# Cosine attention: where VectorE normalises the small network's rows within a group of four batches

## The chip, the cores and the metric

The kernel runs on the eight cores of one Trainium2 chip. Each core runs the same program on its own copy of the inputs, and the cores do not talk to each other. The metric is the device time of the slowest core in microseconds (us). Engines: PE is TensorE, with its weight loads listed apart as PEld; DVE is VectorE; ACT is ScalarE; POOL is GpSimd; SP is SyncE, which only issues DMAs here.

## The reference

The whole is a stack of four gated layers on x (64 batches of 128 rows of 128). The change lies in layer 1's cross attention, whose heads compare normalised queries and keys and use no softmax, so that K and V can be multiplied first. Cut to what matters:

```python
def _L1_xattn_ref(Q, K, V, ...):          # Q = layernorm(x); K = V = ctx_1024 (77 rows a batch)
    Qn, Kn, Vn = (_layernorm(t, ln1_g, ln1_b) for t in (Q, K, V))
    q, k, v = (_split_heads(t) for t in (Qn @ wq, Kn @ wk, Vn @ wv))   # 16 heads of 64
    qn, kn = _l2norm(q), _l2norm(k)       # x / max(sqrt(sum of squares), 1e-12)
    attn = einsum('bhqd,bhkd->bhqk', qn, kn)
    out = einsum('bhqk,bhkd->bhqd', attn, v).reshape(B, Nq, 1024)
    x = Q + out @ wo + bo
    xn = _layernorm(x, ln2_g, ln2_b)      # the rows that the change moves
    h = gelu(xn @ w1 + b1)                # the small network, 128 -> 512 -> 128
    return x + h @ w2 + b2
# in reference(): x = x + tanh(g_xattn[1]) * _L1_xattn_ref(_layernorm(x), ctx_1024, ctx_1024, ...)
```

## The kernel before, in words

The program is eight stages one after the other: attn0, ffn0, xattn1 (this one, class `CosineAttention`), ffn1, attn2, ffn2, attn3, ffn3. A later stage needs a maximum over all of x, so up to and with ffn1 every core works on all 64 batches: 16 groups of T = 4 batches. The order is written out by hand: each engine has one instruction queue, filled by its own function (`pe`, `act`, `pool`, `dve`), whose `body` is called once a group and loops over the batches b = 0 to 3. Engines meet through semaphores only.

In step b every engine prepares the batch after it (`ahead`) and finishes batch b. PE projects the keys of `ahead` (lines 1595 to 1597), attends batch b - 1 (1643), multiplies V and K (`key_value`, 1609), projects the values, takes the product through Wo (`through_wo`, 1624), projects the queries, and turns batch b's queries (`turn_queries`, 1633). ACT squares the keys and copies them (1735, 1744), copies the 64 x 64 matrices (1767), and takes square roots of the sums of squares (`norms`, 1755). DVE sums the squares (1932), bounds the root from below (1935), inverts it (1939), scales the values by the keys' inverse norms (`values`, 1947) and copies the matrix (1955). POOL multiplies the queries by their inverse norms (`unit_queries`, 1863), which waits for the second count of `invq`, the reciprocal of line 1939.

The small network of the group before is woven in between. In b = 0 DVE adds bias and residual and takes the rows' moments (`sums`, 1962 to 1973); POOL makes the inverse deviation of them (`rstd2`, 1855 and 1857), which it queues ahead of that step's `unit_queries`. In b = 1 DVE normalises the rows (`norm_sums`, 1980, four instructions, one a batch), PE transposes them (`mlp` step 0, 1653) ahead of `through_wo`, ACT copies the result out of PSUM (1774), and PE multiplies by w1 in four pieces (`mlp` steps 1 to 4, 1661), each of which ACT empties (1778). GELU (1782), the second matrix (1668) and the residual follow in b = 3. The stretch shown in the rows is one such passage from b = 0 to b = 1, in the middle of the stage.

Two waits matter. PE's step 0 (1653) waits for `xn2`, which the last of `norm_sums` counts up. ACT's copy (1774) stands in its queue behind the keys' root of the same step (1755), which waits for DVE's keys' sum (1932).

Of the kernel before, what the change touches and what calls it, by code (L numbers as in the profile page):

```python
# [27 lines left out]
P = 128  # L28
S = 77
T = 4  # L30
# [17 lines left out]
def wait(eng, sem, value):  # L48

    if value > 0:  # L50
        eng.wait_ge(sem, value)
# [39 lines left out]
class Core:  # L91
# [115 lines left out]
    def pause(k, dve):  # L207

        dve.memset(k.paused[:], 0.0)
# [9 lines left out]
    def ln_stats(k, dve, g, N):  # L219

        for t in range(T):
            last = dve.bn_stats(k.stats[g.u][:, t, :], g.tile(k.x, t))
        last.then_inc(k.s_stats, 1)
        dve.wait_ge(k.s_stats, N + 1)
        k.pause(dve)
        for t in range(T):
            last = dve.bn_aggr(k.mom[g.u][:, t, :], k.stats[g.u][:, t, :])  # L227
        last.then_inc(k.s_mom, 1)
# [1259 lines left out]
class CosineAttention:  # L1488
# [392 lines left out]
    def dve(f, dve):  # L1881
        k, s = f.k, f.s
        L0 = k.ln_first(f.stage)

        def moments(g):
            N, u = g.n, g.u
            k.ln_stats(dve, g, L0 + N)
            dve.wait_ge(f.ctx_in[u], 16 * (g.it + 1))
            for t in range(T):
                last = dve.bn_stats(f.cstats[u][:, t, :], f.cx[u][:, t, :])  # L1890
            last.then_inc(s["cstats"], 1)
            dve.wait_ge(s["cstats"], N + 1)
            k.pause(dve)
            for t in range(T):
                last = dve.bn_aggr(f.cmom[u][:, t, :], f.cstats[u][:, t, :])
            last.then_inc(s["cmom"], 1)

        def inputs(g):
            N, u = g.n, g.u
            k.ln_apply(dve, g, L0 + N, f.Q)  # L1900
            dve.wait_ge(k.s_xn, L0 + N + 1)
            dve.wait_ge(s["r2"], N + 1)
            wait(dve, k.s_xT, k.ln_first(f.stage) + N)
            for t in range(T):
                last = dve.tensor_scalar(f.Q2[:, t, :], f.Q[u][:, t, :], f.r2[u][:, t:t + 1], None, ALU.mult)
            last.then_inc(s["q2"], 1)
            dve.wait_ge(s["crstd"], N + 1)
            wait(dve, s["cT"], N)
            for t in range(T):
                last = dve.tensor_scalar(f.cn[:, t, :], f.cx[u][:, t, :], f.cmom[u][:, t, 0:1], f.crstd[u][:, t:t + 1],  # L1910
                                         ALU.subtract, ALU.mult)
            last.then_inc(s["cn"], 1)

        def parts(g, what):

            at = 4 * g.n + (1 if what == "c" else 3)
            if what == "c":
                dve.wait_ge(s["cnT"], g.n + 1)
                whole, (high, low) = f.cnT[g.u], f.c_parts[g.u]
            else:  # L1920
                dve.wait_ge(s["QnT"], g.n + 1)
                whole, (high, low) = f.QnT[g.u], f.q_parts[g.u]
            dve.tensor_copy(high, whole).then_inc(s["parts"], 1)
            dve.wait_ge(s["parts"], at + 1)
            dve.tensor_tensor(low, whole, high, ALU.subtract).then_inc(s["parts"], 1)  # L1925

        def inverse_norms(g, b, what):

            m = g.n * T + b
            j, n, e = (0, S, "k") if what == "k" else (1, P, "q")  # L1930
            dve.wait_ge(s["sq" + e], m + 1)
            dve.tensor_reduce(f.ss[j][0:n], f.sq[j][0:n].rearrange("p (h d) -> p h d", h=HEADS), AX,  # L1932
                              ALU.add).then_inc(s["ss" + e], 1)
            dve.wait_ge(s["n" + e], m + 1)
            dve.tensor_scalar(f.norm[j][0:n], f.norm[j][0:n], 1e-12, None, ALU.max).then_inc(s["inv" + e], 1)
            dve.wait_ge(s["inv" + e], 2 * m + 1)
            if what == "q":
                wait(dve, s["qn"], m)
            dve.reciprocal(f.inv[j][0:n], f.norm[j][0:n]).then_inc(s["inv" + e], 1)  # L1939

        def values(g, b):

            m = g.n * T + b
            dve.wait_ge(s["v"], m + 1)
            dve.wait_ge(s["invk"], 2 * m + 2)
            wait(dve, s["at"], m - 1)
            dve.tensor_tensor(f.vs[b % 2].rearrange("p (h d) -> p h d", h=HEADS),
                              f.slot(2, S).rearrange("p (h d) -> p h d", h=HEADS),
                              f.inv[0][0:S].unsqueeze(2).broadcast_to([S, HEADS, f.hd]), ALU.mult).then_inc(s["vs"], 1)

        def copy_matrix(g, b):
            m = g.n * T + b
            dve.wait_ge(s["mm"], m + 1)
            wait(dve, s["out"], m)
            dve.tensor_copy(f.ms.rearrange("p a b -> p (a b)"), f.slot(0)).then_inc(s["ms"], 1)

        def sums(g):

            N = g.n
            dve.wait_ge(s["out"], (N + 1) * T)  # L1960
            wait(dve, s["fin"], N)
            dve.tensor_tensor(f.x2a, k.bank(f.O).rearrange("p (t d) -> p t d", t=T),
                              f.bo[:].unsqueeze(1).broadcast_to([P, T, P]), ALU.add).then_inc(s["x2"], 1)
            dve.wait_ge(s["x2"], 2 * N + 1)
            dve.tensor_tensor(f.x2, f.x2a, f.Q[g.u], ALU.add).then_inc(s["x2"], 1)
            dve.wait_ge(s["x2"], 2 * N + 2)
            for t in range(T):
                last = dve.bn_stats(f.stats2[:, t, :], f.x2[:, t, :])
            last.then_inc(s["stats2"], 1)
            dve.wait_ge(s["stats2"], N + 1)  # L1970
            k.pause(dve)
            for t in range(T):
                last = dve.bn_aggr(f.mom2[:, t, :], f.stats2[:, t, :])
            last.then_inc(s["mom2"], 1)

        def norm_sums(g):
            N = g.n
            dve.wait_ge(s["rstd2"], N + 1)
            for t in range(T):
                last = dve.tensor_scalar(f.xn2[:, t, :], f.x2[:, t, :], f.mom2[:, t, 0:1], f.rstd2[:, t:t + 1],  # L1980
                                         ALU.subtract, ALU.mult)
            last.then_inc(s["xn2"], 1)

        def residual(g, last=False):

            N = g.n
            dve.wait_ge(s["y"], N + 1)
            dve.scalar_tensor_tensor(out=f.x2a, in0=f.x2, scalar=k.tanh_g[:, 1:2],
                                     in1=f.b2[:].unsqueeze(1).broadcast_to([P, T, P]), op0=ALU.mult,
                                     op1=ALU.add).then_inc(s["gated"], 1)  # L1990
            dve.wait_ge(s["gated"], 2 * N + 1)
            dve.tensor_tensor(f.x2, f.x2a, k.bank(f.MISC).rearrange("p (t d) -> p t d", t=T), ALU.add).then_inc(s["gated"], 1)
            dve.wait_ge(s["gated"], 2 * N + 2)
            dve.tensor_tensor(g.tiles(k.x), g.tiles(k.x), f.x2, ALU.add).then_inc(s["fin"], 1)
            if last:
                dve.wait_ge(s["fin"], N + 1)
                dve.sem_inc(k.s_stage, 1)

        def body(g, has_prev, has_next):
            for b in range(T):  # L2000
                ahead = (g, b + 1) if b < T - 1 else (g.next(), 0)
                more = b < T - 1 or has_next
                if b == 1 and has_prev:
                    norm_sums(g.prev())
                if more:
                    inverse_norms(*ahead, "k")
                    values(*ahead)
                copy_matrix(g, b)
                if b == 0 and has_prev:
                    sums(g.prev())  # L2010
                if b == 1 and has_next:
                    inputs(g.next())
                if b == 2 and has_next:
                    parts(g.next(), "c")
                if more:
                    inverse_norms(*ahead, "q")
                if b == 2 and has_next:
                    parts(g.next(), "q")
                if b == 3 and k.two_ahead(g):
                    moments(g.next().next())  # L2020
                if b == 3 and has_prev:
                    residual(g.prev())
# [11 lines left out]
        dve.wait_ge(k.s_prep, k.prepared(f.stage))  # L2034
        parts(k.first(f.stage), "c")
        parts(k.first(f.stage), "q")
        inverse_norms(k.first(f.stage), 0, "k")
        values(k.first(f.stage), 0)
        inverse_norms(k.first(f.stage), 0, "q")
        k.over_groups(f.stage, body)  # L2040
        sums(k.last(f.stage))
        norm_sums(k.last(f.stage))
# [686 lines left out]
```

## Time and profile before

| | |
|---|---|
| median of 3 runs (lowest, highest) | 2178.33 us (2170.69, 2325.7) |
| the profiled execution | 2172.88 us |
| span of its slowest core, first to last instruction | 2171.0 us |
| spans of the eight cores | 2157.3 to 2171.0 us |
| this stage, about | 825 to 1610 us of the span |
| busy over the span: PE, PEld, DVE, ACT, POOL | 88%, 67%, 67%, 48%, 29% |

The span is 1.9 us shorter than the profiled execution's own time, which also holds what lies around the first and last instruction. Every core runs this stage with the same instructions.

### The profile page before, as it was taken

To read this page: it belongs to the slowest core of one execution; us is meant where nothing else is said; L and a number is where in the kernel's file an instruction comes from. 1 tells how busy PE (TensorE), PEld (TensorE's weight loads), DVE (VectorE), ACT (ScalarE), POOL (GpSimd) and SP (SyncE) were. 2 spreads that over 40 slices of the span, in tenths; PEclk is the share of its full clock that TensorE was granted. 3 is DMA by queue.
4 is the path that set the end of the run, shared out by engine and by line. 5 is a ranking of instruction groups with operands and counts; after the bars stand their busy time and mean duration, and the time that the engine had idled before them with its cause. 6 is when DMAs were issued, how large, how long until landed. Compare 5 with 4: busy or idle time off the path is not lost.

```text
span 2171.0 us, 48057 instructions; the slowest of 8 cores (2157.3 to 2171.0 us)
## 1 busy us (share of the span) xinstructions
PE 1907.7 (88%) x19508; PEld 1456.8 (67%) x19508; DVE 1460.4 (67%) x3669; ACT 1052.6 (48%) x1595; POOL 627.0 (29%) x650
## 2 busy tenths in 40 slices
PE   5999999789999988999999999999963858588599
PEld 3666666568888876777777777777742335365498
DVE  3777777566665647777777777777729668548444
ACT  2555555433434325666666666666631624314221
POOL 2122111135554542322222222323103016243100
PEclk9999999889999998999999999999975975575599
DMA  6000000053534410000000000000001000110100
GB/s 195 9 9 9 12 9 6 24 119 81 117 80 108 91 46 7 5 4 4 5 7 4 4 5 4 5 4 2 2 1 39 0 18 1 59 51 1 39 1 11
DMA packets 33026, 64.86 MB, mean 30 GB/s; under 512 B 5465, under 2 KB 11464, under 8 KB 32040
## 3 DMA queue, kind: packets, MB, share of 16 engines
q1 hardware_dynamic: 31712, 61.43, 11.5%
q8 instruction: 156, 2.56, 0.5%
q14 instruction: 62, 0.51, 0.1%
q10 hardware_dynamic: 1096, 0.37, 0.1%
HBM read 60.70 MB, written 1.08 MB: 28 GB/s over the span
## 4 chain that ended last, share of the span: by engine, by line
PE 45%; DVE 21%; ACT 8%; issue 5%; POOL 2%; DMA 1%; SPq 0%; DVEq 0%; POOLq 0%; ACTq 0%
PE psum L1237 6%; PE psum L1215 3%; PE psum L1217 3%; PE psum L1216 3%; PE psum L1661 3%; DVE sb_arena L1932 3%; PE psum L2377 3%; PE psum L1595 2%; PE psum L793 2%; DVE sb_arena L1980 2%; PE psum L1643 2%; PE psum L1597 2%; PE psum L1596 2%; PE psum L2096 2%; DVE sb_rounded L1925 1%
## 5 line engine op out<-in xcount | busy, mean ns | idle before, releaser
L1863 POOL TENSOR_TENSOR sb_arena<-sb_arena 128x1024 f32<-128x1024 f32 x64 | 122.5, 1915 | 486.4 <-DVE sb_arena L1939 486.4
L1316 POOL TENSOR_TENSOR sb_arena<-sb_arena 128x512 f32<-128x512 f32 x144 | 185.6, 1297 | 218.7 <-DVE sb_arena L1428 137.6
L1428 DVE TENSOR_TENSOR sb_arena<-sb_arena,psum 128x512 f32<-128x512 f32 x160 | 108.6, 685 | 170.1 <-PE psum L1217 118.9
L1291 ACT ACTIVATE sb_arena<-psum 128x512 f32<-128x512 f32 x160 | 95.7, 598 | 195.7 <-PE psum L1217 192.6
L1932 DVE TENSOR_REDUCE sb_arena<-sb_arena 77x16 f32<-77x1024 f32 (+1 forms) x128 | 154.6, 1208 | 50.7 <-ACT sb_arena L1739 30.9
L1595 PE MATMUL psum<-sb_rounded 128*77 128x512 f32 (+1 forms) x384 | 181.6, 473 | 5.6 <-DVE sb_rounded L1925 3.9
L1237 PEld LDWEIGHTS psum<-sb_f_down,sb_arena 128*128 128x128 f32 x1280 | 169.3, 195 | 18.3 <-POOL sb_arena L1316 6.3
L1237 PE MATMUL psum<-sb_f_down,sb_arena 128*128 128x128 f32 x1280 | 172.2, 279 | 2.7 <-POOL sb_arena L1316 2.5
L531 ACT ACTIVATE sb_arena<-psum 77x1024 f32<-77x1024 f32 x128 | 130.8, 1022 | 89.6 <-PE psum L418 89.6
L1596 PE MATMUL psum<-sb_rounded 128*77 128x512 f32 (+1 forms) x384 | 152.0, 396 | 0.0
L1597 PE MATMUL psum<-sb_rounded 128*77 128x512 f32 (+1 forms) x384 | 151.8, 395 | 0.0
L1215 PE MATMUL psum<-sb_rounded 128*128 128x512 f32 x320 | 142.0, 444 | 0.0
L233 POOL TENSOR_TENSOR sb_ln_ve<-sb_ln_mom,sb_eps 128x4 f32<-128x4 f32 x72 | 15.0, 209 | 426.9 <-DVE sb_ln_mom L227 426.9
L1643 PEld LDWEIGHTS psum<-sb_arena 128*128 128x128 f32 x1024 | 122.5, 191 | 16.2 <-issue 10.4
L1217 PE MATMUL psum<-sb_rounded 128*128 128x512 f32 x320 | 128.9, 403 | 0.0
L1643 PE MATMUL psum<-sb_arena 128*128 128x128 f32 x1024 | 126.1, 276 | 2.5 <-ACT sb_arena L1761 1.2
L1216 PE MATMUL psum<-sb_rounded 128*128 128x512 f32 x320 | 128.0, 400 | 0.0
L616 DVE TENSOR_REDUCE sb_arena<-psum 128x8 f32<-128x616 f32 x128 | 101.2, 791 | 30.9 <-PE psum L398 30.9
L249 PE MATMUL psum<-sb_ident,sb_arena 128*128 128x128 f32 x224 | 48.2, 354 | 80.3 <-DVE sb_arena L241 65.9
L241 DVE TENSOR_SCALAR sb_arena<-sb_x,sb_ln_mom,sb_ln_rstd 128x128 f32<-128x128 f32 x288 | 105.2, 450 | 18.3 <-POOL sb_ln_rstd L235 18.3
L398 PE MATMUL psum<-sb_arena 32*128 32x308 f32 x512 | 102.0, 473 | 6.1 <-DVE sb_arena L616 6.1
L1739 ACT ACTIVATE sb_arena<-psum 128x1024 f32<-128x1024 f32 x64 | 65.4, 1022 | 82.6 <-PE psum L1597 82.6
(284 smaller groups left out, 4528.8 us busy)
## 6 DMA issues: line engine op xcount, KB each, us to landing
sb_arena<-f_spread SPq DMA_DIRECT2D x32, 1024.0 KB
sb_arena<-f_spread SPq DMA_DIRECT2D x2, 2048.0 KB
sb_arena<-in_ctx_T_dram SPq DMA_DIRECT2D x20, 154.0 KB, 2.2
sb_arena<-in_ctx_tok_dram SPq DMA_DIRECT2D x16, 154.0 KB
sb_x<-in_x_dram SPq DMA_DIRECT2D x2, 1216.0 KB, 17.8
sb_x_wide<-in_f_w_dram SPq DMA_DIRECT2D x1, 2048.0 KB, 9.2
sb_arena<-in_f_w_dram SPq DMA_DIRECT2D x4, 512.0 KB, 7.0
sb_x<-in_x_dram SPq DMA_DIRECT2D x1, 1152.0 KB, 12.9
```

The source lines that it names most:

```text
L531: act.activation(a.pT[m % 2][:, 2 * hf:2 * hf + 2, :], k.psum[0:S, a.ST[2 * hf]:a.ST[2 * hf] + 2, :], ACT.Exp).then_inc(s["exp"], 1)
L1215: pe.matmul(out, high, f.xh[g.u], start=True, stop=False)
L1216: pe.matmul(out, high, f.xl[g.u], start=False, stop=False)
L1217: return pe.matmul(out, low, f.xh[g.u], start=False, stop=True)
L1237: last = pe.matmul(k.bank(f.Y)[:, t * P:(t + 1) * P], f.h[c % f.ring][:, t * P:(t + 1) * P], w.down[:, c, :], start=(c == 0 and t == 0), s ...
L1316: pool.tensor_tensor(f.h[c % f.ring], f.prod[c % 2], f.spread[g.u][:, c, :], ALU.mult).then_inc(s["h"], 1)
L1595: pe.matmul(bank, high[:, own], w_high[:, cols], start=True, stop=False)
L1596: pe.matmul(bank, high[:, own], w_low[:, cols], start=False, stop=False)
L1597: last = pe.matmul(bank, low[:, own], w_high[:, cols], start=False, stop=True)
L1643: last = pe.matmul(k.bank(f.O)[:, b * P:(b + 1) * P], f.qts[:, p, :], f.ms[:, p, :], start=(p == 0), stop=(p == f.pairs - 1))
L1863: pool.tensor_tensor(q, q, f.inv[1].unsqueeze(2).broadcast_to([P, HEADS, f.hd]), ALU.mult).then_inc(s["qn"], 1)
L1932: dve.tensor_reduce(f.ss[j][0:n], f.sq[j][0:n].rearrange("p (h d) -> p h d", h=HEADS), AX, ALU.add).then_inc(s["ss" + e], 1)
```

## The change

`inverse_norms` is split in two: `square_sums` (the sum over the squares) and `inverse_norms` (bound and reciprocal). The two halves still follow each other everywhere but in one place: in batch 0 of every group with a group before it, `norm_sums` of that group now stands between the queries' sum and their bound. It no longer opens batch 1. No other engine's code changes.

```diff
-        def inverse_norms(g, b, what):
+        def square_sums(g, b, what):
             ...
             dve.tensor_reduce(f.ss[j][0:n], f.sq[j][0:n].rearrange("p (h d) -> p h d", h=HEADS), AX,
                               ALU.add).then_inc(s["ss" + e], 1)
+
+        def inverse_norms(g, b, what):
+
+            m = g.n * T + b
+            j, n, e = (0, S, "k") if what == "k" else (1, P, "q")
             dve.wait_ge(s["n" + e], m + 1)
             dve.tensor_scalar(f.norm[j][0:n], f.norm[j][0:n], 1e-12, None, ALU.max).then_inc(s["inv" + e], 1)
...
             for b in range(T):
                 ahead = (g, b + 1) if b < T - 1 else (g.next(), 0)
                 more = b < T - 1 or has_next
-                if b == 1 and has_prev:
-                    norm_sums(g.prev())
                 if more:
+                    square_sums(*ahead, "k")
                     inverse_norms(*ahead, "k")
                     values(*ahead)
                 copy_matrix(g, b)
...
                 if b == 2 and has_next:
                     parts(g.next(), "c")
+                if more:
+                    square_sums(*ahead, "q")
+                if b == 0 and has_prev:
+                    norm_sums(g.prev())
                 if more:
                     inverse_norms(*ahead, "q")
```

DVE's queue at the end of batch 0 and the start of batch 1, before (the brackets name the semaphores waited for; 1932 is the sum of squares, of the queries on 128 rows and of the keys on 77, 1935 the bound, 1939 the reciprocal, 1980 `norm_sums`):

```order
L1932 TENSOR_REDUCE sb_arena<-sb_arena 128x16 [waits x1_sqq]
L1935 TENSOR_SCALAR sb_arena<-sb_arena 128x16 [waits x1_nq]
L1939 RECIPROCAL sb_arena<-sb_arena 128x16 [waits x1_qn,x1_invq]
L1980 TENSOR_SCALAR sb_arena<-sb_arena 128x128 [waits x1_rstd2]
L1980 TENSOR_SCALAR sb_arena<-sb_arena 128x128 x3
L1932 TENSOR_REDUCE sb_arena<-sb_arena 77x16 [waits x1_sqk]
L1935 TENSOR_SCALAR sb_arena<-sb_arena 77x16 [waits x1_nk]
L1939 RECIPROCAL sb_arena<-sb_arena 77x16 [waits x1_invk]
L1947 TENSOR_TENSOR sb_arena<-psum,sb_arena 77x1024 [waits x1_at,x1_invk,x1_v]
```

The same place now (line numbers after the split are higher: 1940 is the bound, 1944 the reciprocal, 1985 `norm_sums`, 1952 `values`):

```order
L1932 TENSOR_REDUCE sb_arena<-sb_arena 128x16 [waits x1_sqq]
L1985 TENSOR_SCALAR sb_arena<-sb_arena 128x128 [waits x1_rstd2]
L1985 TENSOR_SCALAR sb_arena<-sb_arena 128x128 x3
L1940 TENSOR_SCALAR sb_arena<-sb_arena 128x16 [waits x1_nq]
L1944 RECIPROCAL sb_arena<-sb_arena 128x16 [waits x1_qn,x1_invq]
L1932 TENSOR_REDUCE sb_arena<-sb_arena 77x16 [waits x1_sqk]
L1940 TENSOR_SCALAR sb_arena<-sb_arena 77x16 [waits x1_nk]
L1944 RECIPROCAL sb_arena<-sb_arena 77x16 [waits x1_invk]
L1952 TENSOR_TENSOR sb_arena<-psum,sb_arena 77x1024 [waits x1_at,x1_invk,x1_v]
```

The four instructions of `norm_sums`, with their wait for `x1_rstd2`, have moved ahead of two small instructions, the queries' bound and reciprocal. They are still behind the queries' sum and ahead of the keys' sum.

PE's queue at the place that waits for them is the same before and now (1597 ends the values' projection, 1653 is `mlp` step 0, 1624 `through_wo`, 1661 `mlp` step 1):

```order
L1597 MATMUL psum<-sb_rounded 77x512
L1653 MATMUL psum<-sb_ident,sb_arena 128x128 [waits x1_fin,x1_xn2]
L1653 MATMUL psum<-sb_ident,sb_arena 128x128 x3
L1624 MATMUL psum<-sb_x_wide,sb_arena 64x128 [waits x1_kc,x1_atb]
L1624 MATMUL psum<-sb_x_wide,sb_arena 64x128 x15
L1661 MATMUL psum<-sb_arena,sb_x_w 128x512 [waits x1_xT2s]
L1595 MATMUL psum<-sb_rounded 128x512 [waits x1_atb]
```

Nothing moved here; what the first 1653 waits for is counted up by the last row of `norm_sums` above.

## Rows read from the trace of the kernel before

**Rows 1.** The page, busy time of each engine: us, share of the span, instructions.

```profile
PE 1907.7 (88%) x19508; PEld 1456.8 (67%) x19508; DVE 1460.4 (67%) x3669; ACT 1052.6 (48%) x1595; POOL 627.0 (29%) x650
```

**Rows 2.** Busy time in a stretch of this stage, with granted clock and DMA.

```profile
core 6: us, PE busy (x) PEld busy (x) DVE busy (x) ACT busy (x) POOL busy (x), PEclk, DMA share, GB/s
900.00:1500.00 600.00, 575.53 (x5843) 438.56 (x5842) 460.93 (x1020) 390.31 (x518) 165.82 (x169) 1.00 0.02 4
```

**Rows 3.** Who waited for whom, 900 to 1580 us: total us, times, longest.

```profile
PE psum L1653 <- DVE sb_arena L1980: 14.1, 14, 1.1
...
PE psum L1661 <- ACT sb_arena L1774: 4.9, 14, 0.3
```

**Rows 4.** The chain that ended last, 1121 to 1129 us: start, length, what.

```profile
1123.72 2.64 DVE sb_arena L1980 x4
1126.36 1.14 DVE sb_arena L1932
```

**Rows 5.** DVE in order of time: start, length, line, idle before and releaser.

```profile
1121.79 1.19 DVE L1932 TENSOR_REDUCE sb_arena<-sb_arena 128x16 f32<-128x1024 f32 x1
1123.26 0.17 DVE L1935 TENSOR_SCALAR sb_arena<-sb_arena 128x16 f32<-128x16 f32 x1 [0.28 <-ACT sb_arena L1755]
1123.47 0.25 DVE L1939 RECIPROCAL sb_arena<-sb_arena 128x16 f32<-128x16 f32 x1
1123.64 2.73 DVE L1980 TENSOR_SCALAR sb_arena<-sb_arena 128x128 f32<-128x128 f32 x4
1126.29 1.20 DVE L1932 TENSOR_REDUCE sb_arena<-sb_arena 77x16 f32<-77x1024 f32 x1
...
1128.32 1.22 DVE L1947 TENSOR_TENSOR sb_arena<-psum,sb_arena 77x1024 f32<-77x1024 f32 x1
```

**Rows 6.** POOL in the same stretch.

```profile
1121.95 0.20 POOL L1855 TENSOR_TENSOR sb_arena<-sb_arena,sb_eps 128x4 f32<-128x4 f32 x1 [4.09 <-DVE sb_arena L1973]
1122.23 1.01 POOL L1857 TENSOR_TENSOR sb_arena<-sb_arena,sb_minus_half 128x4 f32<-128x4 f32 x1
1123.86 1.90 POOL L1863 TENSOR_TENSOR sb_arena<-sb_arena 128x1024 f32<-128x1024 f32 x1 [0.63 <-DVE sb_arena L1939]
```

**Rows 7.** norm_sums by its line: ns shortest/median/longest, in the stage, then at its end.

```profile
L1980 DVE TENSOR_SCALAR sb_arena<-sb_arena x56: 253/334/2046, 928.8 to 1566.0; 128x128 f32<-128x128 f32 x56
...
L1980 DVE TENSOR_SCALAR sb_arena<-sb_arena x4: 338/342/345, 1602.6 to 1603.3; 128x128 f32<-128x128 f32 x4
```

**Rows 8.** ACT in the same stretch.

```profile
1124.94 0.58 ACT L1767 ACTIVATE sb_arena<-psum 128x512 f32<-128x512 f32 x1
1127.52 0.22 ACT L1755 ACTIVATE sb_arena<-sb_arena 77x16 f32<-77x16 f32 x1 [2.00 <-DVE sb_arena L1932]
1127.64 0.76 ACT L1774 ACTIVATE sb_arena<-psum,sb_x_ln_b,sb_x_ln_g 128x512 f32<-128x512 f32 x1
```

**Rows 9.** PE in the same stretch.

```profile
1124.98 0.39 PE L1597 MATMUL psum<-sb_rounded 128*77 128x512 f32 x1
1126.42 0.66 PE L1653 MATMUL psum<-sb_ident,sb_arena 128*128 128x128 f32 x4 [1.05 <-DVE sb_arena L1980]
1127.01 1.10 PE L1624 MATMUL psum<-sb_x_wide,sb_arena 64*64 64x128 f32 x32
1128.46 1.12 PE L1661 MATMUL psum<-sb_arena,sb_x_w 128*128 128x512 f32 x2 [0.35 <-ACT sb_arena L1774]
...
1131.68 1.04 PE L1633 MATMUL psum<-sb_ident,sb_arena 128*128 128x128 f32 x8
```

**Rows 10.** A sum of squares on DVE beside POOL, one batch later.

```profile
1135.64 1.90 POOL L1863 TENSOR_TENSOR sb_arena<-sb_arena 128x1024 f32<-128x1024 f32 x1 [9.87 <-DVE sb_arena L1939]
...
1136.51 1.22 DVE L1932 TENSOR_REDUCE sb_arena<-sb_arena 77x16 f32<-77x1024 f32 x1 [1.02 <-ACT sb_arena L1735]
```

**Rows 11.** DVE in an earlier group, and PE in the first one that waits.

```profile
928.82 2.73 DVE L1980 TENSOR_SCALAR sb_arena<-sb_arena 128x128 f32<-128x128 f32 x4
...
882.60 0.66 PE L1653 MATMUL psum<-sb_ident,sb_arena 128*128 128x128 f32 x4 [0.84 <-DVE sb_arena L1980]
```

More of the change, by code:

```diff
@@ L2036, in dve @@
         parts(k.first(f.stage), "q")
+        square_sums(k.first(f.stage), 0, "k")
         inverse_norms(k.first(f.stage), 0, "k")
         values(k.first(f.stage), 0)
+        square_sums(k.first(f.stage), 0, "q")
         inverse_norms(k.first(f.stage), 0, "q")
```

## Prediction

> **What bounds the kernel now.** I read the page first: PE is busy 88% of the span [rows 1], so it is the engine whose idle time is worth something. The windows of this stage come next: 575.53 of 600 us busy at a granted clock of 1.00 [rows 2]. That leaves 24.47 us in 600. One group takes about 48.7 us: four groups lie between the starts of `norm_sums` at 928.82 and at 1123.64 [rows 5, 11], and 194.82 / 4 = 48.7. So PE idles 24.47 / 600 x 48.7 = 2.0 us a group, and no reordering that leaves PE's work alone can give more than that, as far as PE's modelled ends can be trusted. The list of waits says where most of it lies: 14 times, 14.1 us in all, PE waits for `norm_sums` before it transposes the rows (1653), and 14 times, 4.9 us in all, for ACT's copy of them before the first w1 piece (1661) [rows 3]. Together that is 1.36 us of the 2.0. The chain of work that ended last runs through the same place: `norm_sums` for 2.64 us, then the keys' sum of squares for 1.14 us [rows 4], then ACT. The end is therefore set here by DVE's order, and PE only follows.
>
> The timelines show why `norm_sums` is long. Its four instructions take 2.73 us in the stage, starting at 1123.64 [rows 5], but the four after the last group start from 1602.6 to 1603.3 at 338 to 345 ns each, which is 0.7 + 0.34 = 1.04 us, say 1.1 [rows 7]. One of them in the stage takes up to 2046 ns [rows 7]. What differs is POOL: `unit_queries` starts at 1123.86, 0.22 us after `norm_sums`, and ends at 1125.76 [rows 6]. The reciprocal just ahead of `norm_sums` in DVE's queue is what releases it. One DVE instruction thus appears to stand still until POOL is done.
>
> The Trainium skill, "SBUF — State Buffer", section "Who interferes with whom", has a rule for this: VectorE's tensor_scalar in a two-port mode and a GpSimd instruction share a port pair, and whoever starts second is blocked for the whole of the other. By that rule the sum below stands, since it frees the whole of the difference; were the length the instruction's own, the sum would be zero. The trace agrees with the rule so far as 2.73 us beside POOL against 1.1 us without it goes.
>
> **The change, part by part.** No instruction is added or removed. DVE's split of `inverse_norms` changes nothing outside batch 0 and costs nothing. In batch 0, of 15 groups (all but the first), `norm_sums` now comes right after the queries' sum and before their bound.
>
> Start of `norm_sums`: it needs POOL's `rstd2`, whose second half runs from 1122.23 for 1.01 us, to 1123.24 [rows 6]. DVE is free from 1121.79 + 1.19 = 1122.98 [rows 5]. So it starts at about 1123.27, which is when the bound started before (1123.26), and the 0.28 us in which DVE waited for the root [rows 5] are now spent waiting for POOL instead. Nothing is hidden there and nothing lost. The work on POOL is the same, ahead of `unit_queries` in its queue as before.
>
> Length: POOL's next instruction is `unit_queries`, which cannot start before the reciprocal that is now behind `norm_sums`. I take 1.1 us; the bounds are 1.04 and 2.73 [rows 5, 7]. It is nearest to the rows of the same instruction with POOL idle.
>
> The keys' sum after it: in the rows before, from the bound's start (1123.26) to the start of the keys' sum (1126.29) is 3.03 us [rows 5]. Now, from 1123.27: `norm_sums` 1.1 less an overlap of about 0.08 with the next instruction, then the bound and the reciprocal, 0.21 + 0.17 = 0.38 us by their starts in the same rows, together 1.40. The keys' sum starts at 1124.67, 1.6 us earlier. The squares that it needs were ready early enough: DVE had no wait there, and ACT was already past them at its copy at 1124.94 [rows 8], after which it needs nothing of DVE until 1755.
>
> ACT: the keys' root starts when the sum is done, 1124.67 + 1.23 = 1125.90, and its copy of the turned rows 0.12 us behind, at 1126.02 [rows 8]. PE's first w1 piece followed that copy's start by 0.82 us (1127.64 to 1128.46) [rows 8, 9], so ACT would allow it at 1126.84.
>
> PE: the rows are ready at 1124.37, but the values' projection ends with the matmul that starts at 1124.98 and takes 0.39 [rows 9]. Step 0 starts at about 1125.3. `through_wo` follows 0.59 us later as before, at 1125.9; ACT's matrix copy that it needs ends at 1125.52 [rows 8], in time but with only 0.4 us to spare. It takes 1.10 us [rows 9], so PE itself comes to the first w1 piece at 1127.0. PE is last, not ACT: 1128.46 - 1127.0 = 1.45 us earlier. This is the gain of a group: DVE gives 1.6, PE can use 1.45.
>
> What is late next. The queries' inverse norms come 0.21 + 0.17 us after `norm_sums`, so `unit_queries` starts at 1124.88 instead of 1123.86, and ends at 1126.78. PE needs its result at batch 1's `turn_queries`, at 1131.68 - 1.45 = 1130.2 [rows 9], 3.4 us later: no cost. But POOL now lies beside the keys' sum and, from 1126.15, beside their bound. The sum of squares doesn't mind, 1.22 us beside POOL one batch later [rows 10]. The keys' bound is a tensor_scalar like `norm_sums`, and may stand until 1126.78, between 0 and 0.63 us. I take the full 0.63, as the nearest row, `norm_sums` itself, stood until POOL ended. `values` then starts at about 1127.3 and ends at 1128.6, against 1129.54 before [rows 5]. PE needs it for the same `turn_queries` at 1130.2. The margin is 1.6 us, so this block costs PE nothing.
>
> From the first w1 piece on, all engines' work is the same chain as before. It shifts with PE, into the next group's batch 0, so that each group keeps its 1.45 us.
>
> **Sum.** 15 groups x 1.45 = 21.8 us. The first that waits has a shorter PE wait, 0.84 us against 1.05 [rows 9, 11], 0.2 us less. Against the profiled execution, 2172.88 - 21.6 = 2151.3 us, taken as 2151. That execution lies between the two lower of the three runs shown (2170.69 and 2178.33) and 5.5 us below their median, which is the higher of these two; from the median the same gain would give 2157.
>
> **The rivals.** (A) The gain is DVE's alone and something behind it is tighter than the rows show: the blocked bound, ACT's matrix copy, or the queries' sum of batch 1, which now starts 1.0 us earlier where PE is 1.45 earlier. Then 1.0 us a group, 2158. For it speaks that several margins shrink at once (0.4 us at the matrix copy); against it that each of them is still positive. 13%.
>
> (B) The change does not do what it says: `norm_sums` needs 2.7 us wherever it stands. The keys' sum then starts at 1123.27 + 2.65 + 0.38 = 1126.30, as before, and the time is 2173. For it: its rows in the stage all read 2.73. Against it: the four at the end of the stage, on the same shapes [rows 7]. 7%.
>
> (C) Slower: `norm_sums` now makes DVE wait for `rstd2` at a place where the queries' bound, their reciprocal and the keys' sum queue behind it, and before it never waited in a group. POOL has it ready 0.26 us after DVE gets there. If it came later, for instance because its power instruction were held up beside DVE's sum, each us would take back one. It decides from 1.45 us on: then DVE's path is as long as before. At 2.5 us late, twice the 1.29 us from 1121.95 to 1123.24 in which its two instructions run, the loss is 1.05 x 15 = 16 us, 2189. The rows speak against it: `rstd2` already runs beside that sum, at 0.20 and 1.01 us [rows 6]. 4%.
>
> (D) More than forecast: PE loses its other small waits as well, up to all 2.0 us a group: 15 x 2.0 = 30 us, 2143. DVE's 1.6 bounds it, unless the denser order removes waits in batches 2 and 3. 6%. The forecast has the remaining 70%.
>
> **How the numbers follow.** The range runs from 2142 (D) to 2166: A lies inside, and so does half a microsecond a group or the forecast counted from the median. B and C are left out, with a few per cent of the forecast for run-to-run spread. Two per cent, about what a measurement of this kernel can tell from no change, is 43 us or 2.9 us a group, above all that PE idles. So faster by over 2% gets 0.03, slower by over 2%, which C would need at almost three times its price, 0.02, and within 2% 0.95.
>
> **What would show it.** In the profile of the changed kernel `norm_sums` should start right after a wait for POOL's 1857 and take 1.1 us, with no POOL instruction beside it; the keys' sum 1.4 us after its start; PE's wait before 1653 on `norm_sums` gone from the list, and that before 1661 nearly so; the keys' bound (1940) in batch 1 lengthened to about 0.8 us beside POOL; a group 47.2 us long; PE over 98% busy in the stage. I would be wrong if `norm_sums` still took 2 us or more, if PE waited anew for `values` at 1633 or for the matrix copy at 1624, or if DVE waited for POOL over 1 us.

## The result and the profile after

The changed kernel takes 0.989 of the time of the kernel before, with a 95% interval of 0.9858 to 0.9922, which is 24 us of about 2175. The profiled execution took 2155.93 us. The medians of six runs each are 2156.07 us (2147.44 to 2347.41) now and 2224.93 us (2170.69 to 2338.84) before. They lie 69 us apart because three of the six runs before and two of the six now had a lower granted clock on some of their cores and took longer, and the ratio leaves those five out.

The stage itself can be measured far more sharply than the whole. The first and the last sum of squares (1932) on DVE are its same first and last landmarks in every version. The row of their line, of before and then of the changed kernel, gives instructions, ns shortest, median and longest, and the starts of the first and the last:

```profile
L1932 DVE TENSOR_REDUCE sb_arena<-sb_arena x128: 1180/1207/1222, 825.5 to 1584.2; 77x16 f32<-77x1024 f32 x64, 128x16 f32<-128x1024 f32 x64
```

```profile
L1932 DVE TENSOR_REDUCE sb_arena<-sb_arena x128: 1156/1208/1221, 829.6 to 1564.5; 77x16 f32<-77x1024 f32 x64, 128x16 f32<-128x1024 f32 x64
```

Before, they are 1584.2 - 825.5 = 758.7 us apart, now 1564.5 - 829.6 = 734.9. On the eight cores the distance is 758.7 or 758.8 before and 734.7 to 734.9 now, so the cores of one execution agree within 0.2 us. I call it the stage distance. The change takes 23.9 us out of it, 1.6 us for each of the 15 groups. That agrees with the 24 us of the whole; cores differ by up to 10 us in when they reach the stage, in both kernels.

Now the place itself, in the same passage from batch 0 to batch 1. DVE in order of time, against [rows 5]:

```profile
1117.91 1.18 DVE L1932 TENSOR_REDUCE sb_arena<-sb_arena 128x16 f32<-128x1024 f32 x1
1119.39 1.12 DVE L1985 TENSOR_SCALAR sb_arena<-sb_arena 128x128 f32<-128x128 f32 x4 [0.30 <-POOL sb_arena L1857]
1120.43 0.17 DVE L1940 TENSOR_SCALAR sb_arena<-sb_arena 128x16 f32<-128x16 f32 x1
1120.63 0.25 DVE L1944 RECIPROCAL sb_arena<-sb_arena 128x16 f32<-128x16 f32 x1
1120.80 1.16 DVE L1932 TENSOR_REDUCE sb_arena<-sb_arena 77x16 f32<-77x1024 f32 x1
1122.24 0.72 DVE L1940 TENSOR_SCALAR sb_arena<-sb_arena 77x16 f32<-77x16 f32 x1 [0.28 <-ACT sb_arena L1755]
1122.99 0.25 DVE L1944 RECIPROCAL sb_arena<-sb_arena 77x16 f32<-77x16 f32 x1
1123.33 1.22 DVE L1952 TENSOR_TENSOR sb_arena<-psum,sb_arena 77x1024 f32<-77x1024 f32 x1
```

`norm_sums` (1985) waits 0.30 us for POOL and takes 1.12 us instead of 2.73. The keys' sum, the second 1932, starts 1.41 us after it. By its own line `norm_sums` has no long instruction left (shortest, median, longest ns), against 2046 in [rows 7]:

```profile
L1985 DVE TENSOR_SCALAR sb_arena<-sb_arena x64: 336/341/347, 883.7 to 1583.7; 128x128 f32<-128x128 f32 x64
```

POOL, against [rows 6], starts its product (1863) only when the reciprocal (1944) behind `norm_sums` is done:

```profile
1118.35 1.01 POOL L1857 TENSOR_TENSOR sb_arena<-sb_arena,sb_minus_half 128x4 f32<-128x4 f32 x1
1121.03 1.91 POOL L1863 TENSOR_TENSOR sb_arena<-sb_arena 128x1024 f32<-128x1024 f32 x1 [1.67 <-DVE sb_arena L1944]
```

It now lies beside the keys' bound, the second 1940 above, which takes 0.72 us instead of 0.17 (that is its length before, at 1127.77). ACT and PE follow, against [rows 8] and [rows 9]:

```profile
1121.06 0.59 ACT L1767 ACTIVATE sb_arena<-psum 128x512 f32<-128x512 f32 x1
1121.99 0.22 ACT L1755 ACTIVATE sb_arena<-sb_arena 77x16 f32<-77x16 f32 x1 [0.34 <-DVE sb_arena L1932]
1122.11 0.76 ACT L1774 ACTIVATE sb_arena<-psum,sb_x_ln_b,sb_x_ln_g 128x512 f32<-128x512 f32 x1
```

```profile
1121.07 0.39 PE L1597 MATMUL psum<-sb_rounded 128*77 128x512 f32 x1
1121.30 0.60 PE L1653 MATMUL psum<-sb_ident,sb_arena 128*128 128x128 f32 x4
1121.83 1.10 PE L1624 MATMUL psum<-sb_x_wide,sb_arena 64*64 64x128 f32 x32
1122.92 1.13 PE L1661 MATMUL psum<-sb_arena,sb_x_w 128*128 128x512 f32 x2
```

PE's steps from the last values' projection (1597) to the transposes (1653) are 0.23 us apart instead of 1.44, and from `through_wo` (1624) to the first w1 piece (1661) 1.09 instead of 1.45. The list of waits from 900 to 1560 us no longer has PE waiting for `norm_sums` [rows 3]; what is left at this place are short waits of PE's weight loads, and DVE's for POOL (total us, times, longest):

```profile
DVE sb_arena L1985 <- POOL sb_arena L1857: 4.2, 14, 0.3
PEld psum L1661 <- ACT sb_arena L1774: 3.0, 14, 0.2
PEld psum L1624 <- ACT sb_arena L1767: 2.2, 13, 0.2
```

The chain that ended last, which ran through DVE here [rows 4], now runs through PE alone:

```profile
1121.46 0.44 PE psum L1653 x4
1121.90 1.03 PE psum L1624 x32
1122.93 1.11 PE psum L1661 x2
```

The windows show what PE does with it, against [rows 2]:

```profile
core 4: us, PE busy (x) PEld busy (x) DVE busy (x) ACT busy (x) POOL busy (x), PEclk, DMA share, GB/s
900.00:1500.00 600.00, 592.42 (x6061) 455.42 (x6054) 464.03 (x1070) 401.12 (x531) 173.94 (x180) 1.00 0.02 4
```

PE is busy 592.42 of 600 us, 98.7% instead of 95.9%.

### The profile page after: what moved, and what is told of

Its sections match the earlier page's. It is cut to its first block, busy times and chain, and to the rows that moved or that the text cites. A ratio compares the mean times of both kernels' runs of the same rounds, so it can differ in the third digit from the quotient of the medians.

```text
span 2154.1 us, 48057 instructions; the slowest of 8 cores (2133.8 to 2154.1 us)
## 1 busy us (share of the span) xinstructions
PE 1917.2 (89%) x19508; PEld 1465.3 (68%) x19508; DVE 1442.2 (67%) x3669; ACT 1054.7 (49%) x1595; POOL 628.1 (29%) x650
## 4 chain that ended last, share of the span: by engine, by line
PE 53%; DVE 14%; ACT 6%; issue 4%; POOL 2%; DMA 0%; DVEq 0%; SPq 0%; POOLq 0%; ACTq 0%
PE psum L1237 6%; PE psum L1215 3%; PE psum L1217 3%; PE psum L1643 3%; PE psum L1216 3%; PE psum L1661 3%; PE psum L1595 3%; PE psum L2387 3%; PE psum L1597 3%; PE psum L1596 3%; PE psum L1609 2%; PE psum L793 2%; PE psum L1624 2%; PE psum L2106 2%; PE psum L1633 2%
## 5 line engine op out<-in xcount | busy, mean ns | idle before, releaser
L249 PE MATMUL psum<-sb_ident,sb_arena 128*128 128x128 f32 x224 | 48.7, 357 | 78.9 <-DVE sb_arena L241 75.9
```

## The experiments

All edits are to the code of this stage, and the expectations stood before each run. The stage distance, read from the trace, decides in all of them. The whole is too coarse for differences of a few us: the profiled executions of experiments 1 to 5 took 2149.8, 2171.9, 2168.2, 2144.6 and 2152.9 us, while four runs of the changed kernel spread from 2147.4 to 2156.2. In the diffs, `...` marks code left out.

**1. The old order, with POOL held back.** The change does two things at once: it moves `norm_sums` away from POOL's product, and into the time in which DVE waited for the root. This undoes the move and keeps only the first.

```diff
--- the kernel before: pool, body
             for b in range(T):
                 if b == 0 and has_prev:
                     rstd2(g.prev())
+                if b == 0 and has_prev:
+                    pool.wait_ge(s["xn2"], g.n)
                 if b < T - 1 or has_next:
                     unit_queries(...)
```

> The order of before on every engine, but in batch 0 POOL's unit_queries also waits until norm_sums (in batch 1) has ended. The measure is the time from the first to the last sum of squares in the stage, 758.7 us before and 734.8 us in the changed kernel on every core. Theory 1, the whole gain is that POOL no longer runs beside norm_sums: norm_sums takes 1.1 us in its old place, the keys' sum starts 1.6 us earlier as in the changed kernel, and the measure is 735 (734 to 736.5). Theory 2, the gain is that norm_sums fills the time in which DVE waited for the root: the measure stays at 758.7, or gains the 0.28 us a group that is not filled here less, 754 at best.

```profile
L1934 DVE TENSOR_REDUCE sb_arena<-sb_arena x128: 1181/1209/1221, 823.7 to 1558.0; 77x16 f32<-77x1024 f32 x64, 128x16 f32<-128x1024 f32 x64
```

The distance on this core is 734.3 us, and 734.3 to 734.6 on all. DVE at this place, and then POOL:

```profile
1113.38 0.25 DVE L1941 RECIPROCAL sb_arena<-sb_arena 128x16 f32<-128x16 f32 x1
1113.55 1.02 DVE L1982 TENSOR_SCALAR sb_arena<-sb_arena 128x128 f32<-128x128 f32 x4
1114.49 1.20 DVE L1934 TENSOR_REDUCE sb_arena<-sb_arena 77x16 f32<-77x1024 f32 x1
```

```profile
1114.65 1.90 POOL L1863 TENSOR_TENSOR sb_arena<-sb_arena 128x1024 f32<-128x1024 f32 x1 [1.50 <-DVE sb_arena L1982]
```

`norm_sums` (here 1982) takes 1.02 us in its old place, behind the reciprocal, and POOL starts 0.08 us after it. One wait on POOL gives all of the gain, 24.2 us against 23.9. The place in DVE's queue, as such, gives nothing. The Trainium skill, "SBUF — State Buffer", section "Who interferes with whom", has the reason as a port pair that DVE and POOL share and that one of them holds for a whole instruction. The lengths agree with it. This is the second of the four instructions in the kernel before, by itself:

```profile
1123.81 2.04 DVE L1980 TENSOR_SCALAR sb_arena<-sb_arena 128x128 f32<-128x128 f32 x1
```

It ends at 1125.85, 0.09 us after POOL's product. Which of the two should stand is less clear from the records: this instruction's start is written 0.05 us ahead of POOL's (1123.86), and yet it is DVE that stands. Neighbouring DVE records overlap by about 0.08 us here, so the starts do not settle it.

**2. The new order, with POOL busy beside it.** The opposite: the move is kept and POOL is put beside it again.

```diff
--- the changed kernel: a place that nobody reads, then pool, body
+        f.idle = k.cut(f.inner)
...
                 if b == 0 and has_prev:
                     rstd2(g.prev())
+                    pool.tensor_tensor(f.idle, f.wide[:, 0:f.inner], f.wide[:, 0:f.inner], ALU.mult)
```

> The changed kernel, with one more POOL instruction in batch 0 (a product of 128x1024 numbers into a place that nobody reads), right behind rstd2 and so beside norm_sums in its new place. It adds work, and changes no result. Theory 1, POOL beside norm_sums is what costs: norm_sums takes 2.7 us again, the keys' sum starts 1.6 us later, and the measure from first to last sum of squares goes back from 734.8 to 757 to 762. Theory 2, the place in the order is what gains: norm_sums about 1.1 us or the loss hidden, 735 to 738.

```profile
L1934 DVE TENSOR_REDUCE sb_arena<-sb_arena x128: 1155/1209/1222, 831.0 to 1589.5; 77x16 f32<-77x1024 f32 x64, 128x16 f32<-128x1024 f32 x64
```

758.2 us on this core, 758.2 to 758.5 on all: the gain is gone but for 0.3 us. POOL and then DVE:

```profile
1129.47 1.89 POOL L1870 TENSOR_TENSOR sb_arena<-sb_x_wide 128x1024 f32<-128x1024 f32 x1
```

```profile
1129.54 2.68 DVE L1987 TENSOR_SCALAR sb_arena<-sb_arena 128x128 f32<-128x128 f32 x4 [0.30 <-POOL sb_arena L1858]
```

POOL's extra product starts at 1129.47 and ends at 1131.36. `norm_sums` starts 0.07 us after it and takes 2.68 us. Here the DVE instruction that stands still is the first of the four (1.91 us, to 1131.45), where before the change it was the second; the sum is nearly the same. Experiments 1 and 2 together show the cause: with POOL beside it the stage distance is 758, without it 734 to 735, in either order.

**3. `rstd2` one microsecond late.** This prices rival C of the prediction.

```diff
--- the changed kernel: a place that nobody reads, then pool, rstd2
+        f.idle = k.cut(T)
...
             pool.wait_ge(s["ve3"], N + 1)
+            pool.tensor_tensor(f.idle, f.ve3, k.minus_half[:, 0:T], ALU.pow)
             pool.tensor_tensor(f.rstd2, f.ve3, k.minus_half[:, 0:T], ALU.pow).then_inc(s["rstd2"], 1)
```

> The changed kernel, with one more small power instruction (1.0 us) on POOL between the two that make rstd2, so that norm_sums starts 1.0 us later. This prices the prediction's rival C. Theory 1, DVE's path through ACT's copy decides when the first w1 piece starts, with nothing to spare: 1.0 us a group, the measure 734.8 + 15 = 750 (748 to 751). Theory 2, PE itself is as late (the prediction had PE 0.15 us behind DVE's path): at most 0.85 us a group, 747.5 or less. Theory 3, the stage is bound by PE's work and swallows it: under 738.

```profile
L1934 DVE TENSOR_REDUCE sb_arena<-sb_arena x128: 1155/1208/1223, 826.8 to 1576.3; 77x16 f32<-77x1024 f32 x64, 128x16 f32<-128x1024 f32 x64
```

749.5 to 749.7 us, 14.8 more, 0.98 us a group. DVE at this place, and the list of waits:

```profile
1123.30 1.11 DVE L1987 TENSOR_SCALAR sb_arena<-sb_arena 128x128 f32<-128x128 f32 x4 [1.27 <-POOL sb_arena L1859]
```

```profile
DVE sb_arena L1987 <- POOL sb_arena L1859: 17.8, 14, 1.3
PE psum L1662 <- ACT sb_arena L1775: 8.7, 13, 0.7
```

DVE's wait grew from 0.30 to 1.27 us, and all of it arrives at the end: PE now waits for ACT's copy for up to 0.7 us at a time, a wait that the changed kernel's matmul rows do not have. Nothing is to spare on this path in the changed kernel. If that price held further out, which no run shows, rival C would have eaten the gain at 1.6 us more of lateness. In the changed kernel DVE waits 0.30 us for POOL, as forecast.

**4. ACT's copy ahead of the root.** The prediction had PE as the last to arrive at the first w1 piece. In the profile after, the weight loads of that piece (1661) wait for ACT's copy, 3.0 us in 14 times. Putting the copy ahead of the keys' root takes DVE's path out of it.

```diff
--- the changed kernel: act, body
+                if b == 1 and has_prev:
+                    mlp(g.prev(), 0)
                 if more:
                     norms(*ahead, "k")
-                if b in (1, 2) and has_prev:
-                    mlp(g.prev(), 0 if b == 1 else 4)
+                if b == 2 and has_prev:
+                    mlp(g.prev(), 4)
```

> The changed kernel, with ACT's copy of the turned rows in batch 1 put ahead of the keys' root instead of behind it, so that the first w1 piece waits for PE's transposes and the copy only, and no more for DVE's keys' sum. Theory 1, in the changed kernel it is still ACT and DVE that decide there, PE idling 0.2 us a group: 0.1 to 0.25 us a group less, the measure 731 to 733.5 instead of 734.8. Theory 2, PE decides there, as the prediction had it: no change, 734.5 to 735. The root is now up to 0.2 us later, which should cost nothing.

```profile
L1934 DVE TENSOR_REDUCE sb_arena<-sb_arena x128: 1155/1208/1222, 825.5 to 1559.9; 77x16 f32<-77x1024 f32 x64, 128x16 f32<-128x1024 f32 x64
```

734.2 to 734.5 us, 0.4 less or 0.03 us a group. That is between the two theories: neither 731 to 733.5 nor no change. ACT shows why:

```profile
1117.64 0.78 ACT L1774 ACTIVATE sb_arena<-psum,sb_x_ln_b,sb_x_ln_g 128x512 f32<-128x512 f32 x1 [0.29 <-PE psum L1653]
```

Freed of DVE, the copy (1774) waits for PE's transposes instead. If the edit costs nothing elsewhere, the 0.03 us say how far apart DVE's path and PE's own were in the changed kernel: they arrived at practically the same time.

**5. The keys' bound without POOL beside it.** The move pushed POOL's product onto the keys' bound. Is that price hidden?

```diff
--- the changed kernel: pool, body, ahead of unit_queries
+                if b == 0 and has_prev:
+                    pool.wait_ge(s["invk"], 2 * (g.n * T + 2) + 2)
```

> The changed kernel, but in batch 0 POOL's unit_queries also waits until the keys' reciprocal of batch 1 is done, so that it no longer runs beside the keys' bound, which it lengthened from 0.17 to 0.72 us. Theory 1, the lengthened bound costs PE nothing, since values come 1.6 us or so ahead of PE's need: the measure stays at 734.8 (734.4 to 735.1), the bound takes 0.17 us and values start 0.55 us earlier. Theory 2, it delays the queries' sum of batch 1 and through ACT the next keys, and costs: up to 0.5 us a group, 727 to 733. Held back longer, POOL's product ends 1.2 us later, 2 us ahead of PE's need for it.

```profile
1118.85 0.17 DVE L1942 TENSOR_SCALAR sb_arena<-sb_arena 77x16 f32<-77x16 f32 x1 [0.28 <-ACT sb_arena L1755]
1119.40 1.22 DVE L1954 TENSOR_TENSOR sb_arena<-psum,sb_arena 77x1024 f32<-77x1024 f32 x1
```

The bound (1942 here) takes 0.17 us again and `values` start 0.55 us after it instead of 1.09. The distance stays at 734.7 to 734.9 us. The block costs nothing, as the prediction said. (The expectation had POOL's product 1.2 us later than in the changed kernel; it starts 3.37 us after `norm_sums` instead of 1.64, so 1.7 later, and that is hidden too.)

**6. The same move once more.** In batch 2 `parts`, the split of the next group's queries, stands right behind the reciprocal that releases POOL. DVE and then POOL in the changed kernel:

```profile
1141.77 0.25 DVE L1944 RECIPROCAL sb_arena<-sb_arena 128x16 f32<-128x16 f32 x1
1141.94 0.36 DVE L1923 CAST sb_rounded<-sb_arena 128x512 fp32r<-128x512 f32 x1
1142.34 2.28 DVE L1925 TENSOR_TENSOR sb_rounded<-sb_arena,sb_rounded 128x512 fp32r<-128x512 f32 x1
```

```profile
1142.17 1.90 POOL L1863 TENSOR_TENSOR sb_arena<-sb_arena 128x1024 f32<-128x1024 f32 x1 [9.61 <-DVE sb_arena L1944]
```

```diff
--- the changed kernel: dve, body
                 if b == 0 and has_prev:
                     norm_sums(g.prev())
+                if b == 2 and has_next:
+                    parts(g.next(), "q")
                 if more:
                     inverse_norms(*ahead, "q")
-                if b == 2 and has_next:
-                    parts(g.next(), "q")
```

> The changed kernel, with the same move made once more: in batch 2 the split of the next group's queries into two rounded parts (parts, 0.36 us and then 2.28 us beside POOL's unit_queries) stands between the queries' sum of squares and their bound, instead of behind the reciprocal that releases POOL. It should then take about 1.1 us in all and start in the time in which DVE waits for the root. Theory 1, PE's work is the bound: it idled 7.6 of 600 us in the changed kernel, 0.6 us a group, so at most that is to be had, and it is had only where DVE's chain still makes PE wait, before the second matrix (0.34 us a group): the measure from first to last sum of squares goes from 734.8 to 728 to 731, 4 to 7 us of the whole, 0.2 to 0.3%. Theory 2, DVE's chain through this stretch is what sets the group's length: 1.6 us a group, 711. Theory 3, nothing, 734 to 735, and all of it shows up as DVE idle.

```profile
L1932 DVE TENSOR_REDUCE sb_arena<-sb_arena x128: 1156/1215/1222, 827.0 to 1547.1; 77x16 f32<-77x1024 f32 x64, 128x16 f32<-128x1024 f32 x64
```

DVE and then POOL with the edit:

```profile
1132.63 0.42 DVE L1923 CAST sb_rounded<-sb_arena 128x512 fp32r<-128x512 f32 x1
1133.08 0.69 DVE L1925 TENSOR_TENSOR sb_rounded<-sb_arena,sb_rounded 128x512 fp32r<-128x512 f32 x1
1134.09 0.18 DVE L1940 TENSOR_SCALAR sb_arena<-sb_arena 128x16 f32<-128x16 f32 x1 [0.31 <-ACT sb_arena L1755]
```

```profile
1134.69 1.90 POOL L1863 TENSOR_TENSOR sb_arena<-sb_arena 128x1024 f32<-128x1024 f32 x1 [9.62 <-DVE sb_arena L1944]
```

The second half (1925) is done before POOL starts and takes 0.69 us instead of 2.28. The stage distance is 720.1 to 720.3 us on all cores, 14.6 less than in the changed kernel. None of the three theories had this: it is twice what theory 1 allowed and some six tenths of theory 2. Against the kernel before, the whole takes 0.981 of the time, interval 0.9767 to 0.9854. The median of its four times, 2136.8 us, is below the lowest of the changed kernel, 2147.44. What was wrong is the idle time on which theory 1 rested. PE's rows gave 0.6 us a group, but 14.6 / 15 = 0.97 came back. The waits of PE's weight loads, in the changed kernel and then with the edit, tell more:

```profile
PEld psum L1633 <- DVE sb_arena L1952: 10.8, 25, 0.7
PEld psum L1668 <- ACT sb_arena L1782: 7.4, 13, 0.6
```

```profile
PEld psum L1668 <- ACT sb_arena L1782: 1.3, 1, 1.3
PEld psum L1633 <- DVE sb_arena L1952: 0.3, 1, 0.3
```

These waits of the weight loads, 18.2 us or 1.3 us a group, go down to 1.6 us in all. The matmul rows of the changed kernel, whose ends are modelled, have only 4.3 us before 1668 and 0.3 us before 1633 for them. What came back, 0.97, lies between the two counts. The place of the change itself reads the same way. Before, PE's matmul rows waited 14.1 + 4.9 us there [rows 3], 1.36 us a group. Its weight loads waited longer:

```profile
PEld psum L1653 <- DVE sb_arena L1980: 20.7, 14, 1.5
PEld psum L1661 <- ACT sb_arena L1774: 8.2, 14, 0.6
```

Together these are 2.1 us a group, and 1.6 came back. That the waits of the weight loads are the missing part is read from these counts; no run takes away one of them alone. With the edit PE is busy 598.68 of the 600 us.

**7. Both edits.** `parts` as in experiment 6 and ACT's copy ahead of the root, the diffs of experiments 4 and 6 together.

> The changed kernel with both: parts of the queries ahead of their bound in batch 2, and ACT's copy ahead of the keys' root in batch 1. ACT's copy first alone gave 0.4 us of the measure (734.4), so by theory 1 this is that much under the run with parts alone, 727.5 to 730.5, and PE idles under 0.3 us a group. If the copy was held back by PE alone, the two runs are equal within 0.2 us. By theory 2 of that run, 711.

719.5 to 720.0 us on the cores, up to 0.6 less than in experiment 6; over the whole 0.9832 of the time before, interval 0.9787 to 0.9878, which cannot be told from experiment 6. The difference is as small as in experiment 4, so the place of ACT's copy is worth nearly nothing in either. The absolute number missed for the same reason as in experiment 6.

## Why the prediction was right, and where it missed

The mechanism was right and the ratio came close. The step that failed is PE's arrival at the first w1 piece: the prediction made PE the limit there and let it use only 1.45 of DVE's 1.6 us a group, where 1.6 came back. A second statement was wrong too, though the sum did not use it: that PE's idle time of 2.0 us a group is a ceiling.

- **What bounds.** Right: DVE's order set the end here, and the time came back until PE was as late (experiments 3 and 4).
- **The cause of the 2.73 us.** Right, and shown from both sides by experiments 1 and 2. The forecast length was 1.1 us, measured 1.12; the keys' sum was forecast 1.40 us after the start of `norm_sums`, measured 1.41. Rival B is out.
- **The wait for `rstd2`.** Right: 0.30 us, where the forecast had 1123.27 - 1122.98 = 0.29.
- **PE's arrival.** This is the failed step, the term of the sum that was mis-sized: 1.45 us a group, measured 23.9 / 15 = 1.6. The prediction had PE reach the first w1 piece 1127.0 - 1123.27 = 3.73 us after the start of `norm_sums`; it came after 1122.92 - 1119.39 = 3.53. The prediction said that PE, not ACT, would be last there. ACT's forecast of 1126.84 - 1123.27 = 3.57 us was the better one, and by experiment 4 the two paths arrive within some 0.03 us, so DVE's 1.6 us were all usable. Step by step from the start of `norm_sums`: the transposes were forecast 2.03 us behind it and came after 1.91; `through_wo` 2.63 and 2.44; the w1 piece 3.73 and 3.53. Most of the first 0.12 us lies between the start of the projection's last matmul and the transposes (0.23 us, where I took 0.32). Another 0.06 lies between the transposes and `through_wo` (0.53, where I took 0.59 from a row with a wait in front). That is 0.20 us in this passage; over the 15 groups it averages 0.15, which makes the 2.3 us between 21.6 forecast and 23.9 measured.
- **The matrix copy.** I gave it 0.4 us of margin. The weight loads of `through_wo` wait 0.17 us for it (2.2 us in 13 times in the list of waits), so the margin was used up. Rival A named it. DVE's path is 3.03 - 1.41 = 1.62 us shorter by these rows and 1.59 came back, so it can have cost next to nothing; no run takes this wait away.
- **The new block at the keys' bound.** Right: 0.55 us against 0.63 forecast, and free (experiment 5).
- **PE's idle time as a ceiling.** Wrong, without harm to this forecast. "No reordering that leaves PE's work alone can give more" than 2.0 us a group is refuted by experiment 6: (758.7 - 720.2) / 15 = 2.6 us a group came out of the stage with the same work on PE. The busy time itself seems to have held waiting: in 600 us, 575.53 us of it for 5843 matmul records before is 98.5 ns each, and 598.68 for 6183 in experiment 6 is 96.8. The caveat about modelled ends should have been the main clause. It let rival D stop at 2143, and spoiled the expectation of experiment 6.
- **The group's length.** Right: forecast 48.7 - 1.45 = 47.2 us. From the first `norm_sums` to the fifteenth, which leaves out the shorter last group, are 683.8 us before (879.82 to 1563.59) and 660.7 now (883.66 to 1544.38), so a group was 48.8 us and is 47.2. The base was taken 0.1 us too short and the gain 0.15 too small, and the two cancel in part by luck.
- **The whole.** The forecast of a ratio was 2151 / 2172.88 = 0.990; measured 0.989. The time itself, 2151, was forecast from the profiled execution of before. The profiled execution of the changed kernel has 2155.93 and the median is 2156.07, inside the range of 2142 to 2166. The 5 us between say nothing of the steps: the stage gave back more than forecast, and four runs of the changed kernel spread over 9 us. Nor are the 69 us between the two medians what the change gives; the sum forecast 21.6 of them, and the stage shows 23.9.

## What to carry to other kernels

When a DVE instruction is far longer in one place than in another of the same shape, look at what POOL runs beside it, and at which instruction released POOL: if it is the one just ahead in DVE's own queue, swap the two, or hold POOL back, which gave the same here. The waiting time into which the instruction moved was not worth anything in itself (experiment 1). Count PE's idle time by its weight loads' waits as well as by its matmul rows, before calling it a ceiling.

## What the runs showed of the hardware

- The DVE instruction that stood was not always the same one. Before the change it was the second of the four `norm_sums` instructions, up to 2046 ns, POOL having started 0.22 us after the first. In experiment 2 it was the first, up to 1910 ns, POOL having started 0.07 us ahead. Both ended 0.09 us after POOL's product.
- Not every DVE instruction is affected: sums of squares took 1.16 to 1.22 us beside POOL as elsewhere, while a bound over 77x16 numbers grew from 0.17 to 0.72 us and a subtraction of 128x512 numbers, both operands in SBUF, from 0.69 to 2.28 (experiment 6).
- In the changed kernel PE's matmul rows show 7.6 us of idle time in 600 (0.6 us a group), and its weight loads 18.2 us of waits before 1633 and 1668 in 660 (1.3 us a group). Taking those waits away gave 0.97 us a group.
